# Expert steps of a fused two-layer block: the transposes of the next token rows move from in front of the gate and up products to behind them

## The chip, the cores and the metric

The kernel runs on one core of one Trainium2 chip. The metric is the device time of one execution, in microseconds, as the median of several runs.

## The reference, cut to what matters

Two transformer-like layers work on `x` of 4 x 512 tokens with 512 features. Layer 0 adds an mLSTM cross attention and a mixture of experts; layer 1 adds a sigmoid attention and a gated feed-forward network. The change touches only the mixture of experts:

```python
scores = sigmoid(x @ router_w.T)                      # 16 experts
_, topk_idx = top_k(scores + e_bias[None, :], 4)      # 4 of them per token
combine = zeros((T, E)).at[arange(T)[:, None], topk_idx].add(topk_w)
def step(acc, xs):
    gu_w, d_w, c = xs
    gu = x @ gu_w.T                                   # 512 -> 2 x 192
    g, u = split(gu, 2, axis=1)
    y = silu(g) * u @ d_w.T                           # 192 -> 512
    return (acc + c[:, None] * y, None)
routed, _ = scan(step, zeros_like(x), (gate_up_proj, down_proj, combine.T))
shared = silu(x @ shared_gate_w.T) * (x @ shared_up_w.T) @ shared_down_w.T
return routed + shared
```

## The kernel before

**Stages.** The kernel runs five stages one after the other on all engines: mLSTM attention (to about 300 us), routing, the experts (about 380 to 860 us), the sigmoid attention, and the feed-forward network (from about 1030 us to the end). `stage_end` is the barrier between two.

**Tiles and halves.** In the expert stage the tokens stand in tiles of 256 rows, and each tile belongs to one expert. The first 8 tiles are all 2048 tokens through the shared expert; the other 47 are rows that were routed, gathered by token number. Each tile is worked in two halves of 128 rows, so there are 110 halves, u = 0 to 109. Products are made three times, with each float32 operand split into a rounded part (`_hi`) and the rest (`_lo`): `product3` issues hi x hi, hi x lo and lo x hi for each chunk of the contraction (lines 1458 to 1460).

**One step on each engine.** Every engine walks the same steps, one for each half u, in a loop with four steps in its body. Each engine has its own instruction list, written by hand, and works it strictly in order; semaphores tie them. In step u:

- PE (TensorE), before: `h_turn(u-1)` transposes the hidden values `hh` of the half before (2 matmuls into `pC`, L1603), `x_turn(u+1)` transposes the token rows `xr` of the next half (4 matmuls into `pA`, L1588), `gate_up(u)` makes the 12 gate and up products into `pB`, `down(u-1)` the 6 down products of the half before into `pD`.
- ACT (ScalarE): `h_split(u-1)` (h_hi, L892), `x_split(u+1)` (x_hi, L880, which waits for `x_turn(u+1)`), then, for routed tiles, one split of the weights of a tile ahead: in even steps `gu_split` (gu_hi, L868), in odd steps `dn_split` (dn_hi, L874); then `silu(u)` (sg, L886, which waits for `gate_up(u)`), and `y_keep(u-1)` (yo, L898).
- DVE (VectorE): `h_split(u-1)` (h_lo, L1263), `x_split(u+1)` (x_lo, L1252), `gate(u)` (hh, L1258), then for the shared halves the addition to X, and in odd routed steps `dn_split` (dn_lo, L1271).
- POOL (GpSimd): for each routed tile two indirect DMAs that gather its rows (L705), then the lo part of its gate and up weights (gu_lo, L685).
- SP (SyncE): the loads of the weights two tiles ahead (L509, L510) and one store of `yo` to `Ys` a half (L515).

Steps 14 to 107 are those in which ACT splits weights: 47 even ones with `gu_split` and 47 odd ones with `dn_split`. Steps 1 to 13, and 108, have an `x_turn` and no split. Two buffers (index u mod 2, or the tile's number mod 2) stand behind every tile named here.

Of the kernel before, what the change touches and what calls it, by code (L numbers as in the profile page):

```python
# [93 lines left out]
def done(n, credit=2):  # L94


    return n + 1 + credit
# [18 lines left out]
def build(nc, x, ctx, ctxT, Wi, bi, Wf, bf, ln_scale, router_wT, e_bias, gate_upT, downT,  # L116
          w_gateT, w_upT, w_downT, out):
    with ExitStack() as stack:
# [1326 lines left out]
        def _(pe):  # L1445
# [6 lines left out]
            def product3(out_, pairs, ready=()):  # L1452

                n = len(pairs)
                for c, ((ah, al), (bh, bl)) in enumerate(pairs):
                    if ready:
                        pe.wait_ge(*ready[c])
                    pe.matmul(out_, ah, bh, start=c == 0, stop=False)  # L1458
                    pe.matmul(out_, ah, bl, start=False, stop=False)  # L1459
                    ins = pe.matmul(out_, al, bh, start=False, stop=c == n - 1)  # L1460
                return ins
# [118 lines left out]
            def x_turn(i, k, routed=False):  # L1580
                u, q, wp = 4 * i + k, k % 2, k // 2 % 2
                if routed:
                    pe.wait_ge(row_gathered[wp][q], 16 * (i + k // 4 + 1 - SHARED_T // 2))
                else:
                    pe.wait_ge(xr_loaded[wp], 16 * (i + k // 4 + 1))
                pe.wait_ge(x_lo_e, done(u - 2))
                for c in range(KC):
                    ins = pe.transpose(pA[:, q, c * P:(c + 1) * P], xr[:, wp, q, c * P:(c + 1) * P], ident[:, :])  # L1588
                ins.then_inc(xT_e, 1)

            def gate_up(i, k):
                u, q, wp, n = 4 * i + k, k % 2, k // 2 % 2, 2 * i + k // 2
                pe.wait_ge(x_lo_e, done(u))
                pe.wait_ge(gw_lo, done(n))
                pe.wait_ge(hh_e, done(u - 2))
                product3(pB[:, q, 0:2 * FI], [((x_hi[:, q, c], x_lo[:, q, c]), (gu_hi[:, wp, c], gu_lo[:, wp, c])) for c in range(KC)]).then_inc(gu_e, 1)

            def h_turn(i, k):
                u, q = 4 * i + k, k % 2
                pe.wait_ge(hh_e, done(u))  # L1600
                pe.wait_ge(h_lo_e, done(u - 2))
                for c in range(2):
                    ins = pe.transpose(pC[0:FH, q, c * P:(c + 1) * P], hh[:, q, c * FH:(c + 1) * FH], ident[:, :])  # L1603
                ins.then_inc(hT_e, 1)

            def down(i, k, read_by):
                u, q, wp, n = 4 * i + k, k % 2, k // 2 % 2, 2 * i + k // 2
                pe.wait_ge(h_lo_e, done(u))
                pe.wait_ge(dw_lo, done(n))
                pe.wait_ge(read_by, done(u - 2))  # L1610
                product3(pD[:, q], [((h_hi[:, q, c], h_lo[:, q, c]), (dn_hi[:, wp, c], dn_lo[:, wp, c])) for c in range(2)]).then_inc(dn_e, 1)
# [3 lines left out]
            gate_up(0, 0)  # L1615
            def step(i, k, looped, read_by, next_routed):
                h_turn(i, k - 1)
                if looped or 4 * i + k + 1 < HALVES:
                    x_turn(i, k + 1, next_routed)
                gate_up(i, k)  # L1620
                down(i, k - 1, read_by)

            for i, k, looped in shared_steps(pe):
                step(i, k, looped, y_added, next_routed=False)
            for i, k, looped in border_steps():
                step(i, k, looped, y_added, next_routed=4 * i + k + 1 >= 2 * SHARED_T)
            pe.wait_ge(y_added, done(2 * SHARED_T - 1))
            for i, k, looped in routed_steps(pe):
                step(i, k, looped, y_e, next_routed=True)
# [113 lines left out]
```

## Time and profile before

| what | value |
|---|---|
| median of 3 runs | 1569.78 us (1566.78 to 1578.04) |
| the profiled execution, its own time | 1578.06 us |
| its span | 1576.3 us |
| mean granted TensorE clock | 0.871 of full speed |
| PE busy | 1349.7 us, 86% of the span |
| ACT busy | 568.9 us, 36% |
| DVE busy | 758.6 us, 48% |

The profiled execution is 8.3 us slower than the median and stands at the upper end of the runs. Busy shares are means over the five stages.

### The profile page before, as it was taken

To read this page: it belongs to the slowest core of one execution; us is meant where nothing else is said; L and a number is where in the kernel's file an instruction comes from. 1 tells how busy PE (TensorE), PEld (TensorE's weight loads), DVE (VectorE), ACT (ScalarE), POOL (GpSimd) and SP (SyncE) were. 2 spreads that over 40 slices of the span, in tenths; PEclk is the share of its full clock that TensorE was granted. 3 is DMA by queue.
4 is the path that set the end of the run, shared out by engine and by line. 5 is a ranking of instruction groups with operands and counts; after the bars stand their busy time and mean duration, and the time that the engine had idled before them with its cause. 6 is when DMAs were issued, how large, how long until landed. Compare 5 with 4: busy or idle time off the path is not lost.

```text
span 1576.3 us, 21686 instructions
## 1 busy us (share of the span) xinstructions
PE 1349.7 (86%) x7311; PEld 1159.0 (74%) x7311; DVE 758.6 (48%) x1318; ACT 568.9 (36%) x962; POOL 660.2 (42%) x387
## 2 busy tenths in 40 slices
PE   6479992814999999999997277879999999999998
PEld 2279992813988889888886155668888888888886
DVE  5266668587554444444443798652222222222222
ACT  1444441211356666666665243332122121221211
POOL 0066663220057677677764777213131331322311
PEclk9755555555999999999999598889999999999999
DMA  6185521120258888778886755121010110100002
GB/s 225 51 228 149 153 77 62 53 81 14 80 174 259 257 265 262 247 257 263 259 254 211 231 162 186 40 81 38 4 41 0 40 40 0 40 0 0 0 27 80
DMA packets 82416, 192.66 MB, mean 122 GB/s; under 512 B 10976, under 2 KB 27360, under 8 KB 82368
## 3 DMA queue, kind: packets, MB, share of 16 engines
q1 hardware_dynamic: 69728, 150.60, 29.7%
q0 software_dynamic: 12640, 41.43, 8.7%
q8 instruction: 29, 0.48, 0.1%
q14 instruction: 19, 0.16, 0.0%
HBM read 158.44 MB, written 33.55 MB: 122 GB/s over the span
## 4 chain that ended last, share of the span: by engine, by line
PE 72%; DVE 12%; DMA 6%; issue 3%; POOL 3%; ACT 2%; SPq 1%; DVEq 0%; ACTq 0%; POOLq 0%
PE pB L1458 8%; PE pB L1459 8%; PE pB L1460 8%; PE pB L1530 5%; PE pD L1458 4%; PE pD L1460 4%; PE pD L1459 4%; PE pA L1458 4%; PE pA L1460 4%; PE pA L1459 4%; PE pA L1588 2%; DMA dn_raw<-downT 2%; POOL G L722 2%; DVE X L1312 2%; PE pC L1458 2%
## 5 line engine op out<-in xcount | busy, mean ns | idle before, releaser
L748 POOL TENSOR_TENSOR fh_lo<-fh,fh_hi 128x512 fp32r<-128x512 f32 x64 | 81.6, 1297 | 399.2 <-ACT fh_hi L991 399.2
L685 POOL TENSOR_TENSOR gu_lo<-gu_raw,gu_hi 128x1536 fp32r<-128x1536 f32 x49 | 171.1, 3493 | 136.2 <-ACT gu_hi L868 136.2
L1417 DVE TENSOR_TENSOR fh<-fsg,pB 128x512 f32<-128x512 f32 x64 | 44.0, 688 | 320.5 <-ACT fsg L987 320.5
L987 ACT ACTIVATE fsg<-pA 128x512 f32<-128x512 f32 x64 | 38.4, 600 | 403.6 <-PE pB L1460 403.6
L705 POOL DMA_INDIRECT xr<-Xt,rowtok x94 | 120.4, 1281 | 125.7 <-PE pA L1588 104.6
L1458 PE MATMUL pB<-gu_hi,x_hi 128*128 128x384 f32 x440 | 159.9, 363 | 0.6 <-DVE x_lo L1252 0.6
L1459 PE MATMUL pB<-gu_lo,x_hi 128*128 128x384 f32 x440 | 149.9, 341 | 0.0
L1460 PE MATMUL pB<-gu_hi,x_lo 128*128 128x384 f32 x440 | 149.5, 340 | 0.0
L1258 DVE TENSOR_TENSOR hh<-sg,pB 128x192 f32<-128x192 f32 x110 | 39.0, 354 | 140.8 <-ACT sg L886 140.8
L1458 PE MATMUL pA<-f_hi,w_hi 128*128 128x512 f32 x256 | 100.0, 391 | 0.0
L1460 PE MATMUL pA<-f_hi,w_lo 128*128 128x512 f32 x256 | 99.7, 389 | 0.0
L1459 PE MATMUL pB<-f_lo,w_hi 128*128 128x512 f32 x256 | 99.7, 389 | 0.0
L1460 PE MATMUL pB<-f_hi,w_lo 128*128 128x512 f32 x256 | 99.7, 389 | 0.0
L1458 PE MATMUL pB<-f_hi,w_hi 128*128 128x512 f32 x256 | 99.6, 389 | 0.0
L1459 PE MATMUL pA<-f_lo,w_hi 128*128 128x512 f32 x256 | 99.6, 389 | 0.0
L1530 PEld LDWEIGHTS pB<-v,Cm 128*128 128x128 f32 x512 | 95.8, 292 | 4.7 <-issue 4.7
L1530 PE MATMUL pB<-v,Cm 128*128 128x33 f32 x512 | 95.6, 363 | 4.3 <-DVE Cm L1091 4.0
L1263 DVE TENSOR_TENSOR h_lo<-pC,h_hi 96x256 fp32r<-96x256 f32 x110 | 46.2, 420 | 87.1 <-ACT h_hi L892 87.1
L880 ACT ACTIVATE x_hi<-pA 128x512 fp32r<-128x512 f32 x110 | 65.7, 597 | 60.7 <-PE pA L1588 58.7
L898 ACT ACTIVATE yo<-pD 128x512 f32<-128x512 f32 x94 | 56.1, 596 | 87.3 <-PE pD L1460 87.1
L1458 PE MATMUL pD<-dn_hi,h_hi 96*128 96x512 f32 x220 | 86.1, 391 | 1.2 <-DVE h_lo L1263 1.2
L722 POOL DMA_INDIRECT G<-Ys,slot x64 | 71.8, 1122 | 35.5 <-issue 18.1
(261 smaller groups left out, 3409.3 us busy)
## 6 DMA issues: line engine op xcount, KB each, us to landing
gu_raw<-gate_upT SPq DMA_DIRECT2D x49, 768.0 KB, 5.4
Ys<-yo SPq DMA_DIRECT2D x94, 256.0 KB, 3.4
dn_raw<-downT SPq DMA_DIRECT2D x49, 384.0 KB, 6.7
Mb<-M_dram SPq DMA_DIRECT2D x8, 2048.0 KB, 10.8
X<-x SPq DMA_DIRECT2D x4, 1024.0 KB, 11.4
ctxTb<-ctxT SPq DMA_DIRECT2D x4, 1024.0 KB, 12.9
cx<-ctx SPq DMA_DIRECT2D x16, 256.0 KB, 4.4
WQb<-W_dram SPq DMA_DIRECT2D x16, 256.0 KB, 5.6
```

The lines of the kernel that those rows point to most:

```text
L685: pool.tensor_tensor(gu_lo[:, p], gu_raw[:, p], gu_hi[:, p].bitcast(F32), ALU.subtract).then_inc(gw_lo, 1)
L705: pool.indirect_dma_start(out=xr[:, p, q, :], out_offset=None, in_=Xt, in_offset=bass.IndirectOffsetOnAxis(ap=rowtok[:, r:r + 1], axis=0)) ...
L722: pool.indirect_dma_start(out=G[:, i, k, :], out_offset=None, in_=Ys, in_offset=bass.IndirectOffsetOnAxis(ap=slot[:, t, k:k + 1], axis=0)) ...
L748: pool.tensor_tensor(fh_lo[:, k % 2, j], fh[:, j], fh_hi[:, k % 2, j].bitcast(F32), ALU.subtract).then_inc(fh_lo_ready, 1)
L880: act.activation(flat(x_hi[:, q]), pA[:, q], ACT.Copy).then_inc(x_hi_e, 1)
L898: act.activation(yo[:, q], pD[:, q], ACT.Copy).then_inc(y_e, 1)
L1263: dve.tensor_tensor(flat(h_lo[:, q]), pC[0:FH, q, 0:2 * P], flat(h_hi[:, q]).bitcast(F32), ALU.subtract).then_inc(h_lo_e, 1)
L1417: dve.tensor_tensor(fh[:, j], fsg[:, j], pB[:, j], ALU.mult).then_inc(fh_ready, 1)
L1458: pe.matmul(out_, ah, bh, start=c == 0, stop=False)
L1459: pe.matmul(out_, ah, bl, start=False, stop=False)
L1460: ins = pe.matmul(out_, al, bh, start=False, stop=c == n - 1)
L1530: ins = pe.matmul(pB[:, h // 8, h % 8 * V1:(h % 8 + 1) * V1], Cm[:, p, h], v1[:, p, h], start=c == 0 and h % 8 == 0, stop=True, skip_group ...
```

## The change

In each step PE issues `gate_up(u)` first and `x_turn(u+1)` after it; before, it was the other way round. Nothing else is changed: no wait, no buffer, and no line of another engine.

```diff
             def step(i, k, looped, read_by, next_routed):
                 h_turn(i, k - 1)
+                gate_up(i, k)
                 if looped or 4 * i + k + 1 < HALVES:
                     x_turn(i, k + 1, next_routed)
-                gate_up(i, k)
                 down(i, k - 1, read_by)
```

On PE, in one step of the loop over the shared tiles (those of the routed loop are moved alike), `pC<-ident,hh` is `h_turn`, `pA<-ident,xr` is `x_turn`, the rows into `pB` are gate and up products (12 of them, shortened here) and the rows into `pD` down products:

```order
 L1603 MATMUL pC<-ident,hh 96x128 x2
-L1588 MATMUL pA<-ident,xr 128x128 x4
 L1593 REGISTER_ALU
...
 L1459 MATMUL pB<-gu_lo,x_hi 128x384
 L1460 MATMUL pB<-gu_hi,x_lo 128x384
+L1588 MATMUL pA<-ident,xr 128x128 x4
 L1458 MATMUL pD<-dn_hi,h_hi 128x512
```

The four transposes now stand between the last gate and up product and the first down product.

On ACT, in two steps of the routed loop, an odd one and an even one, the rows are the same before and after the change:

```order
L892 ACTIVATE h_hi<-pC 96x256
L880 ACTIVATE x_hi<-pA 128x512
L874 ACTIVATE dn_hi<-dn_raw 96x1024
L886 ACTIVATE sg<-pB 128x192
L898 ACTIVATE yo<-pD 128x512
L892 ACTIVATE h_hi<-pC 96x256
L880 ACTIVATE x_hi<-pA 128x512
L868 ACTIVATE gu_hi<-gu_raw 128x1536
L886 ACTIVATE sg<-pB 128x192
L898 ACTIVATE yo<-pD 128x512
```

Nothing moved here: `x_hi`, which waits for `x_turn`, and the split of the weights still stand ahead of `sg`, the silu.

## Rows read from the trace of the kernel before

**Rows 1.** The page: busy us of each engine (share of the span), instructions.

```profile
PE 1349.7 (86%) x7311; PEld 1159.0 (74%) x7311; DVE 758.6 (48%) x1318; ACT 568.9 (36%) x962; POOL 660.2 (42%) x387
```

**Rows 2.** Windows of the routed steps: busy us of each engine, clock, DMA share, GB/s.

```profile
700.00:800.00 100.00, 98.45 (x567) 89.80 (x566) 48.43 (x83) 66.97 (x118) 71.58 (x36) 1.00 0.81 259
```

**Rows 3.** Timeline, PE, one undisturbed step: start us, us, instruction.

```profile
703.45 0.38 PE L1603 MATMUL pC<-ident,hh 128*96 128x128 f32 x2
703.67 0.60 PE L1588 MATMUL pA<-ident,xr 128*128 128x128 f32 x4
...
704.03 0.42 PE L1458 MATMUL pB<-gu_hi,x_hi 128*128 128x384 f32 x1
...
706.22 0.39 PE L1458 MATMUL pD<-dn_hi,h_hi 96*128 96x512 f32 x1
...
707.59 0.38 PE L1603 MATMUL pC<-ident,hh 128*96 128x128 f32 x2
```

**Rows 4.** Timeline, a step where ACT came late, and the start of the next.

```profile
550.63 1.49 ACT L868 ACTIVATE gu_hi<-gu_raw 128x1536 fp32r<-128x1536 f32 x1 [1.34 <-PE pB L1460]
...
552.02 0.31 ACT L886 ACTIVATE sg<-pB 128x192 f32<-128x192 f32 x1
...
552.37 0.35 DVE L1258 TENSOR_TENSOR hh<-sg,pB 128x192 f32<-128x192 f32 x1 [2.35 <-ACT sg L886]
...
552.77 0.42 PE L1603 MATMUL pC<-ident,hh 128*96 128x128 f32 x2 [0.84 <-DVE hh L1258]
...
553.23 0.38 ACT L892 ACTIVATE h_hi<-pC 96x256 fp32r<-96x256 f32 x1 [0.41 <-PE pC L1603]
...
553.67 0.60 ACT L880 ACTIVATE x_hi<-pA 128x512 fp32r<-128x512 f32 x1
...
554.16 1.05 ACT L874 ACTIVATE dn_hi<-dn_raw 96x1024 fp32r<-96x1024 f32 x1
...
554.30 0.69 DVE L1252 TENSOR_TENSOR x_lo<-pA,x_hi 128x512 fp32r<-128x512 f32 x1 [0.23 <-ACT x_hi L880]
```

**Rows 5.** Timeline, DVE, two instructions back to back.

```profile
494.25 0.35 DVE L1258 TENSOR_TENSOR hh<-sg,pB 128x192 f32<-128x192 f32 x1 [1.14 <-ACT sg L886]
...
494.52 1.22 DVE L1271 TENSOR_TENSOR dn_lo<-dn_raw,dn_hi 96x1024 fp32r<-96x1024 f32 x1
```

**Rows 6.** Timeline, DVE: `hh` of halves 13 and 107.

```profile
443.24 0.35 DVE L1258 TENSOR_TENSOR hh<-sg,pB 128x192 f32<-128x192 f32 x1 [1.15 <-ACT sg L886]
...
848.59 0.35 DVE L1258 TENSOR_TENSOR hh<-sg,pB 128x192 f32<-128x192 f32 x1 [1.13 <-ACT sg L886]
```

**Rows 7.** PE's waits, 440 to 858 us: total us, times, longest.

```profile
PE pC L1603 <- DVE hh L1258: 8.9, 11, 2.0
```

**Rows 8.** Timeline, PE: the longest wait of the stage, and the next step.

```profile
655.21 0.63 PE L1603 MATMUL pC<-ident,hh 128*96 128x128 f32 x2 [1.96 <-DVE hh L1258]
...
661.01 0.38 PE L1603 MATMUL pC<-ident,hh 128*96 128x128 f32 x2
```

**Rows 9.** Timeline, PE: the second longest wait.

```profile
500.48 0.42 PE L1603 MATMUL pC<-ident,hh 128*96 128x128 f32 x2 [1.20 <-DVE hh L1258]
```

**Rows 10.** Windows, columns as in rows 2; the clock stands third from the end.

```profile
500.00:510.00 10.00, 9.38 (x56) 8.45 (x57) 4.42 (x8) 6.78 (x13) 7.25 (x4) 1.00 0.72 227
...
656.00:657.00 1.00, 1.00 (x6) 1.00 (x5) 0.42 (x1) 0.53 (x2) 1.00 (x1) 0.50 1.03 215
...
965.00:970.00 5.00, 3.59 (x14) 1.92 (x12) 4.90 (x10) 3.13 (x5) 4.09 (x4) 1.00 0.67 188
```

**Rows 11.** Tile view of dn_raw, then of xr: issue to landing.

```profile
DMA to landing us min/median/max: 5.4/6.5/9.0
...
DMA to landing us min/median/max: 3.3/4.6/6.9
```

**Rows 12.** Timeline, SP: a store and the load of weights behind it.

```profile
496.05 0.35 SPq L515 DMA_DIRECT2D Ys<-yo  x1
...
498.08 0.36 SPq L509 DMA_DIRECT2D gu_raw<-gate_upT  x1
```

## The prediction

> **What bounds the kernel now.** I read the page first: PE is the busiest engine, 86% of the span, far ahead of the others [rows 1]. That is a mean over five stages, so I went to windows of the expert stage: from 700 to 800 us PE is busy 98.45 us of 100, at the full clock, while ACT has 67 and DVE 48 [rows 2]. The stage is PE's as long as PE finds its inputs ready.
>
> The timeline gives the length of a step. From one `h_turn` to the next PE takes 707.59 - 703.45 = 4.14 us, made of 0.22 us (`h_turn`), 0.36 us (`x_turn`, 703.67 to 704.03), 2.19 us (`gate_up`, to 706.22) and 1.37 us (`down`) [rows 3]. The real steps are a bit longer. `hh` of half 13 starts at 443.24 and that of half 107 at 848.59 [rows 6]: 405.35 us for 94 steps, 4.31 a step, so 405.35 - 94 x 4.14 = 16 us of this stretch is lost in late steps. PE's waits show for whom: for `hh`, 8.9 us in 11 waits [rows 7]. Of the rest, one slow step, below, has 1.7 us; what is left I can't name.
>
> Where such a wait occurs, the chain behind it is plain to see [rows 4]: ACT was late with the split of weights `gu_hi` (550.63), so the silu `sg` behind it started only at 552.02, `hh` at 552.37, and `h_turn` at 552.77, after 0.84 us of idle PE. So PE's step depends on a loop through ACT: `gate_up(u)`, silu, `hh`, `h_turn(u)`. Today the loop is short, since ACT has done `x_hi` and the split of weights while PE makes the gate and up products, and the silu finds ACT free.
>
> **What the change does to PE's own list.** No instruction is added or removed; the 24 matmuls of a step and its waits stay. By itself the new order costs nothing: 0.22 + 2.19 + 0.36 + 1.37 is still 4.14 us. It even gives something. Between the last gate and up product and `h_turn(u)` there now lie `x_turn` and `down`, 0.36 + 1.37 = 1.73 us instead of 1.37, so `hh` may come 0.36 us later than before without stopping PE. If nothing else moved, most of the waits for `hh` would shrink or go.
>
> **What it does to ACT's list.** This is the term that decides. ACT's list is not changed, and in it `x_hi` of half u+1 stands ahead of the split of weights and of the silu of half u. `x_hi` needs `x_turn(u+1)`, which PE now issues after `gate_up(u)`. So ACT waits idle through the products with `x_hi`, and then the weights' split and the silu, the latter ready for long, queue behind it. I count from the start of `h_turn(u-1)` as 0.
>
> Start of `x_turn`: 0.22 + 2.19 = 2.41. Its end: + 0.60 [rows 3] = 3.01. An idle ACT starts 0.04 us after the end of PE's transposes: `h_turn` 552.77 + 0.42 = 553.19, `h_hi` at 553.23 [rows 4]. So `x_hi` at 3.05. The next instruction on ACT follows at 0.49 us (`x_hi` 553.67, `dn_hi` 554.16) [rows 4]: 3.54.
>
> *Even steps.* `gu_hi` at 3.54; the silu 1.39 us later (550.63 to 552.02) = 4.93; `hh` 0.35 later (552.37) = 5.28; `h_turn(u)` 0.40 later (552.77) = 5.68 [rows 4]. PE is through its own list at 4.14, so the step grows by 1.54 us.
>
> *Odd steps.* `dn_hi` at 3.54. How soon the silu can follow it no row shows, since it always waits for PE there; the bounds are its own 1.05 us, and 1.05 less the 0.10 us by which the silu starts ahead of the end of `gu_hi` (1.49 against 1.39) [rows 4]. I take 0.96, the nearest row being that one: silu at 4.50, `hh` at 4.85, `h_turn` at 5.25. The step grows by 1.11 us (1.20 by the other bound).
>
> A pair of steps is 5.68 + 5.25 = 10.93 us instead of 8.28. There are 47 pairs, steps 14 to 107: 47 x 10.93 = 513.7 us. I set that against the 405.35 us that the same 94 steps took, not against 94 x 4.14, because the late steps of before lose their cause: what made `gu_hi` late was mostly weights that landed late, and there is now slack for them. Term: **+108.4 us**.
>
> *Steps without a split* (1 to 13, and 108: 14 of them). ACT has `x_hi` at 3.05 and the silu at 3.54, which alone would be in time. But DVE too has `x_lo` ahead of `hh`: it starts 0.63 after `x_hi` (553.67 to 554.30) [rows 4], at 3.68, and lasts 0.69. An instruction right behind another starts 0.08 us before its end (494.52 against 494.25 + 0.35) [rows 5], so `hh` is at 4.29 and `h_turn` at 4.69. That is 0.55 a step, 14 x 0.55 = **+7.7 us**. In the routed steps `x_lo` ends at 4.37, ahead of the silu, and costs nothing.
>
> **What else moves, and costs nothing.** `down(u-1)` needs `h_lo(u-1)`, which follows `h_turn(u-1)` by about 1.5 us (552.77, `h_hi` 553.23, `h_lo` 0.4 after that for 0.42); it is called at 2.77, later than before. `gate_up(u+1)` needs `x_lo(u+1)`, done at 4.37, and starts at 5.5 or later. If these covers were gone, each would cost PE what it is late, with nothing behind to hide it. `y_keep` now stands behind a later silu (4.93 + 0.22 = 5.15, 0.60 long), so SP stores and, strictly in order behind the store, loads the weights of two tiles ahead later. From the store to the load it is 2.03 us [rows 12], and a load lands 6.5 us after its issue, 9.0 at the worst [rows 11]. In the new step the load goes out at about 2.3, its second half at 2.9, and has landed by 12 even at the worst; it is wanted two steps later, by `gu_hi` at 10.93 + 3.54 = 14.5. The gathers on POOL wait for `x_turn` too, but POOL is busy until then with `gu_lo` of the tile before, and their rows, landing 6.9 us after issue at the worst [rows 11], are wanted more than a pair of steps later. Moving ahead of `x_turn` on PE's queue costs the gathers nothing.
>
> **Sum.** 108.4 + 7.7 = +116 us. On the profiled execution that makes 1578.06 + 116 = 1694 us; on the median 1569.78 + 116 = 1686. The two differ by 8 us, and I can't tell in which stage. If it is late weights in the expert stage, they disappear in the new step and 1694 is right for all runs; if it is elsewhere, 1686. I take 1690.
>
> **Rivals.**
>
> *The clock falls (12%).* After the wait of 1.96 us at 655.21 PE ran at half clock: 0.50 in the window from 656 to 657 [rows 10], and the step lasted 661.01 - 655.21 = 5.80 us [rows 8], 1.66 too long. After the wait of 1.20 us at 500.48 the clock stayed at 1.00 [rows 9, 10]. The new steps have gaps between these: 1.54 us less the 0.16 by which a down product's record runs beyond the next issue (0.39 against 0.23), so 1.4 us in even steps and 1.0 in odd. For a steady clock speaks that from 965 to 970 us PE was busy 3.59 of 5 us, 72%, at 1.00 [rows 10], while the new pair has 8.28 + 0.3 of 10.93, 79%. Against it: these gaps come in every step, not once in ten. As a mechanism of this kernel: every even step that trips it costs 1.66 us, since the gate and up products stretch and nothing behind them has slack. All 47 would give 1690 + 78 = 1768 us, one in three 1716. The Trainium skill has a rule to this effect (TensorE: Matmul & The Clock Gate, "A second HAM failure mode: psum-queue depth-cycling"): a kernel in which PE goes idle briefly between groups of matmuls, often enough, swings between the two clocks. By that rule the forecast's 1690 would be too low; the one row here of a gap close to the new ones, 1.20 us, doesn't bear it out, the one of 1.96 us does.
>
> *ACT's chain is shorter than I count (5%).* If the split of weights did not hold back the silu, each routed step would be like the shared ones, +0.55: 108 x 0.55 = 59, less the 16 us of late steps, 1570 + 43 = about 1613 us. Against it stands the row itself: `sg` 1.39 us behind `gu_hi` on ACT [rows 4].
>
> *Not slower (3%).* The move only adds cover for `h_turn`: the waits of 8.9 us for `hh` [rows 7] shrink and the kernel ends at about 1561 to 1565 us. It decides at the point where `hh` is ready within 1.73 us of the last gate and up product. From the rows it needs, with `x_hi` alone ahead of the silu, 0.60 + 0.04 + 0.49 + 0.35 + 0.40 = 1.9 us even if DVE is free, so the point is missed in every kind of step. It could only be met if ACT took the silu ahead of `x_hi`, and its list says otherwise.
>
> **How the numbers follow.** The forecast has 80%, the clock 12%, the shorter chain 5%, not slower 3%. The forecast's own range: the base of 1686 to 1694, the bounds of the odd steps (47 x 0.09 = 4 us), and errors of 0.1 us in a step that I read off single rows (10 us): 1672 to 1708. The range for 8 in 10 takes in the clock falling in up to one even step in three: 1672 to 1722. About 1% (16 us) is what a measurement of this kernel can tell from no change. Only the last rival is not slower by that: faster by over 1% 0.01, within 1% 0.02, slower 0.97.
>
> **What the new profile would show.** PE's waits for `hh` in about every step, some 1.4 us in even and 1.0 us in odd ones; ACT idle before `x_hi` until `x_turn`, about once a step; hardly any wait of `gu_hi` for a landing; `hh` of half 13 and half 107 about 514 us apart; the clock at 1.00 in between; all other stages unchanged. The prediction would be wrong if the clock column showed 0.50 in many places there, if `sg` began before `x_hi` had run, or if the waits sat on `x_lo` or on a DMA.

## The result and the profile after

The changed kernel takes 1699.96 us (median of 4 runs, 1690.32 to 1707.15), against 1568.28 us for the kernel before (4 runs, 1563.47 to 1578.04): 1.084 times as long, 95% interval 1.0794 to 1.0885. That is 132 us more where 116 were worked out and 1690 us forecast. The profiled execution took 1707.15 us, its span is 1705.3 us, 129.0 more than before.

The page of the changed kernel shows PE busy for 26 us more in sum, and for less of the span, against 86% in [rows 1]:

```profile
PE 1375.6 (81%) x7311; PEld 1148.7 (67%) x7311; DVE 752.6 (44%) x1318; ACT 564.9 (33%) x962; POOL 628.1 (37%) x387
```

In the window of 100 us of the routed steps, PE falls from 98.45 us busy [rows 2] to 79.97, all other engines fall with it, and the clock is 0.97 (columns as in rows 2):

```profile
700.00:800.00 100.00, 79.97 (x416) 67.67 (x417) 35.08 (x62) 49.76 (x89) 48.41 (x27) 0.97 0.60 193
```

`hh` of halves 13 and 107, on DVE's timeline, are 536.92 us apart instead of the 405.35 us of [rows 6]; the stage holds the whole difference (the stretch from half 0 to half 109 grows by 138 us, the others together are 9 us shorter):

```profile
443.42 0.34 DVE L1258 TENSOR_TENSOR hh<-sg,pB 128x192 f32<-128x192 f32 x1
...
980.34 0.35 DVE L1258 TENSOR_TENSOR hh<-sg,pB 128x192 f32<-128x192 f32 x1 [0.47 <-ACT sg L886]
```

PE's waits from 443 to 983 us (total, times, longest) answer to [rows 7], which had 8.9 us in 11. Now there is one in each of the 94 steps:

```profile
PE pC L1603 <- DVE hh L1258: 104.1, 94, 1.4
```

The timeline of an odd step and the even one behind it, `h_turn` at 701.26 to the silu of half 60 at 711.43, shows the chain:

```profile
701.26 0.42 PE L1603 MATMUL pC<-ident,hh 128*96 128x128 f32 x2 [1.29 <-DVE hh L1258]
...
703.64 0.60 PE L1588 MATMUL pA<-ident,xr 128*128 128x128 f32 x4
...
704.27 0.60 ACT L880 ACTIVATE x_hi<-pA 128x512 fp32r<-128x512 f32 x1 [2.17 <-PE pA L1588]
...
704.77 1.05 ACT L874 ACTIVATE dn_hi<-dn_raw 96x1024 fp32r<-96x1024 f32 x1
...
705.72 0.32 ACT L886 ACTIVATE sg<-pB 128x192 f32<-128x192 f32 x1
...
706.07 0.35 DVE L1258 TENSOR_TENSOR hh<-sg,pB 128x192 f32<-128x192 f32 x1 [0.47 <-ACT sg L886]
...
706.48 0.42 PE L1603 MATMUL pC<-ident,hh 128*96 128x128 f32 x2 [0.86 <-DVE hh L1258]
...
708.92 0.60 PE L1588 MATMUL pA<-ident,xr 128*128 128x128 f32 x4
...
709.56 0.60 ACT L880 ACTIVATE x_hi<-pA 128x512 fp32r<-128x512 f32 x1 [2.24 <-PE pA L1588]
...
710.05 1.48 ACT L868 ACTIVATE gu_hi<-gu_raw 128x1536 fp32r<-128x1536 f32 x1
...
711.43 0.32 ACT L886 ACTIVATE sg<-pB 128x192 f32<-128x192 f32 x1
```

ACT sits idle for 2.2 us until the transposes end, then does `x_hi` and the split of weights, and only then, at 705.72 in the odd step, the silu. The last of its products was issued at 703.46, ahead of `x_turn`. PE waits 0.86 us behind the odd step and about 1.3 us behind the even one.

### The profile page after: what moved, and what is told of

It reads as the page before. It is cut to its first block, busy times and chain, and to the rows that moved or that the text cites. A ratio compares the mean times of both kernels' runs of the same rounds, so it can differ in the third digit from the quotient of the medians.

```text
span 1705.3 us, 21686 instructions
## 1 busy us (share of the span) xinstructions
PE 1375.6 (81%) x7311; PEld 1148.7 (67%) x7311; DVE 752.6 (44%) x1318; ACT 564.9 (33%) x962; POOL 628.1 (37%) x387
## 4 chain that ended last, share of the span: by engine, by line
PE 67%; DVE 14%; ACT 9%; issue 7%; DMA 1%; POOL 1%; ACTq 1%; SPq 0%; DVEq 0%; POOLq 0%
PE pB L1458 9%; PE pB L1459 9%; PE pB L1460 9%; PE pB L1530 4%; PE pA L1458 4%; PE pA L1459 4%; PE pA L1460 4%; PE pA L1588 3%; PE pC L1603 3%; ACT gu_hi L868 3%; ACT dn_hi L874 2%; DVE hh L1258 2%; DVE X L1312 2%; ACT sg L886 2%; PE pD L1458 2%
## 5 line engine op out<-in xcount | busy, mean ns | idle before, releaser
L1252 DVE TENSOR_TENSOR x_lo<-pA,x_hi 128x512 fp32r<-128x512 f32 x110 | 76.1, 692 | 270.4 <-ACT x_hi L880 270.4
L1459 PE MATMUL pB<-gu_lo,x_hi 128*128 128x384 f32 x440 | 154.9, 352 | 0.0
L1460 PE MATMUL pB<-gu_hi,x_lo 128*128 128x384 f32 x440 | 154.7, 351 | 0.0
L705 POOL DMA_INDIRECT xr<-Xt,rowtok x94 | 89.7, 954 | 132.8 <-PE pA L1588 112.9
L1603 PE MATMUL pC<-ident,hh 128*96 128x128 f32 x220 | 46.5, 293 | 111.3 <-DVE hh L1258 109.1
L1603 PEld LDWEIGHTS pC<-ident,hh 128*96 128x96 f32 x220 | 18.9, 126 | 158.4 <-DVE hh L1258 115.1
L1458 PE MATMUL pD<-dn_hi,h_hi 96*128 96x512 f32 x220 | 95.7, 435 | 1.2 <-DVE h_lo L1263 1.2
L1458 PEld LDWEIGHTS pB<-gu_hi,x_hi 128*128 128x128 f32 x440 | 86.8, 197 | 9.1 <-DVE x_lo L1252 1.0
L1530 PE MATMUL pB<-v,Cm 128*128 128x33 f32 x512 | 89.2, 348 | 4.4 <-DVE Cm L1091 4.1
L1530 PEld LDWEIGHTS pB<-v,Cm 128*128 128x128 f32 x512 | 89.5, 275 | 4.8 <-ACT v L806 3.6
```

The lines of the kernel that those rows point to most:

```text
L705: pool.indirect_dma_start(out=xr[:, p, q, :], out_offset=None, in_=Xt, in_offset=bass.IndirectOffsetOnAxis(ap=rowtok[:, r:r + 1], axis=0)) ...
L1252: dve.tensor_tensor(flat(x_lo[:, q]), pA[:, q], flat(x_hi[:, q]).bitcast(F32), ALU.subtract).then_inc(x_lo_e, 1)
L1530: ins = pe.matmul(pB[:, h // 8, h % 8 * V1:(h % 8 + 1) * V1], Cm[:, p, h], v1[:, p, h], start=c == 0 and h % 8 == 0, stop=True, skip_group ...
```

## The experiments

Seven kernels try the theory itself, two repeat a pair of them, and three look for the late steps of the kernel before. "13 to 107" is the time between `hh` of these two halves in the profiled execution. Ratios are against the runs of the kernel before on the same chip, whose medians were 1564.5 to 1571.1 us.

| run | median us | ratio, 95% interval | 13 to 107, us |
|---|---|---|---|
| before | 1568.28 | 1 | 405.4 |
| after | 1699.96 | 1.084 (1.0794 to 1.0885) | 536.9 |
| silu first on ACT | 1619.1 | 1.0326 (1.0275 to 1.0378) | 448.0 |
| silu first on ACT, hh first on DVE | 1580.17 | 1.0086 (1.0048 to 1.0124) | 414.4 |
| split of weights behind silu | 1621.57 | 1.0361 (1.0292 to 1.0431) | 448.2 |
| hh first on DVE only | 1791.93 | 1.1482 (1.1421 to 1.1544) | 620.3 |
| all behind silu and hh | 1584.14 | 1.015 (1.0099 to 1.0202) | 412.6 |
| x_turn midway | 1594.18 | 1.015 (1.0111 to 1.0189) | 427.0 |
| filled gaps, first | 1695.47 | 1.0851 (1.0795 to 1.0906) | 522.7 |
| after, again | 1703.07 | 1.0863 (1.0824 to 1.0903) | 535.5 |
| filled gaps, again | 1696.69 | 1.0837 (1.0795 to 1.0879) | 523.1 |
| old PE, split behind silu | 1583.19 | 1.01 (1.0063 to 1.0136) | 418.0 |
| old PE, gathers first | 1583.91 | 1.0087 (1.0052 to 1.0122) | 417.3 |
| old PE, both | 1552.35 | 0.989 (0.9845 to 0.9934) | 390.5 |

### The silu first on ACT

PE keeps its new order; on ACT:

```diff
                 h_split(i, k - 1)
-                if looped or 4 * i + k + 1 < HALVES:
-                    x_split(i, k + 1)
...
                 silu(i, k)
+                if looped or 4 * i + k + 1 < HALVES:
+                    x_split(i, k + 1)
```

> PE's new order, and on ACT the silu of half u (with the split of weights ahead of it) now stands ahead of x_hi of half u+1; DVE's list is left as it is, with x_lo ahead of hh. Theory A (the silu was held behind x_hi and the split on ACT's list): what is left is the wait behind x_lo on DVE, 0.55 us in each of 108 steps, so 1568 + 59 less the 16 us of late steps = about 1611 us, 1605 to 1620, and PE's waits for hh near 0.5 us each. Theory B (the transposes cost time behind the products by themselves, whatever ACT's list): the time stays near 1700. Theory C (x_lo on DVE is what holds hh back in all steps): near 1700 too.

Measured 1619.1 us, inside the span of theory A: 81 of the 132 us are gone without touching PE, so theories B and C fall. The timeline of this kernel shows what is left: DVE does `x_lo` ahead of `hh`, and PE waits 0.29 us.

```profile
700.38 0.69 DVE L1252 TENSOR_TENSOR x_lo<-pA,x_hi 128x512 fp32r<-128x512 f32 x1 [2.33 <-ACT x_hi L880]
...
700.99 0.34 DVE L1258 TENSOR_TENSOR hh<-sg,pB 128x192 f32<-128x192 f32 x1
...
701.39 0.42 PE L1603 MATMUL pC<-ident,hh 128*96 128x128 f32 x2 [0.29 <-DVE hh L1258]
```

### The silu first on ACT, and hh first on DVE

As above, and on DVE:

```diff
                 h_split(i, k - 1)
+                gate(i, k)
                 if looped or 4 * i + k + 1 < HALVES:
                     x_split(i, k + 1)
-                gate(i, k)
```

> As the run before, and on DVE hh now stands ahead of x_lo. Theory A: PE's waits for hh go. The next to come late is x_lo for gate_up of the next half: it ends at 4.37 us of the step, and PE wants it at 4.36, so steps of 4.2 to 4.3 us and a kernel of 1560 to 1580 us, the same as before the change within 1%. Theory B: near 1700 still.

Measured 1580.17 us, at the upper end of what was expected and 0.9% above the kernel before. Undisturbed steps take 4.20 to 4.46 us, as expected or a little longer. PE's waits for `hh` are gone (1.6 us in 3 waits). The name of what comes late next isn't settled. The products start 0.45 us behind `h_turn` here, where the changed kernel has 0.20 to 0.32. `x_lo` ended at 703.41 + 0.69 = 704.10, but the profile puts the gap down to "issue", PE's own sequencer (16.5 us in 65 gaps of this kind), and to `x_lo` only 1.7 us in 4 waits:

```profile
703.41 0.69 DVE L1252 TENSOR_TENSOR x_lo<-pA,x_hi 128x512 fp32r<-128x512 f32 x1 [0.34 <-ACT x_hi L880]
...
703.89 0.38 PE L1603 MATMUL pC<-ident,hh 128*96 128x128 f32 x2
...
704.31 0.19 PEld L1458 LDWEIGHTS pB<-gu_hi,x_hi 128*128 128x128 f32 x1 [0.29 <-issue]
704.34 0.41 PE L1458 MATMUL pB<-gu_hi,x_hi 128*128 128x384 f32 x1
```

With PE's new order and lists on ACT and DVE that fit it, some 120 of the 132 us come back. The other 12 to 14 us stay, and whether PE's order costs them or the new lists do is open: no run has these lists with PE's old order.

### The split of weights behind the silu

ACT keeps `x_split` first and does `gu_split` or `dn_split` after the silu:

```diff
                     x_split(i, k + 1)
+                silu(i, k)
                 if routed and k % 2 == 1 and (looped or 2 * i + (k + 1) // 2 < ETILES) and not kept(i, (k + 1) // 2):
                     dn_split(i, (k + 1) // 2)
                 if routed and k % 2 == 0 and (looped or 2 * i + (k + 2) // 2 < ETILES):
                     gu_split(i, (k + 2) // 2)
-                silu(i, k)
```

> PE's new order; on ACT x_hi stays ahead of the silu, and the split of weights (gu_hi, dn_hi) goes behind the silu. It takes the split's 1.39 and 0.96 us out of the chain and leaves x_hi in it. Theory A: x_hi at 3.05, silu at 3.54, and x_lo on DVE decides: h_turn at 4.69, about 0.55 us a step, 1605 to 1620 us, like the run with the silu first. If instead the split of weights has nothing to do with it, the time stays near 1700.

Measured 1621.57 us, and 448.2 us between halves 13 and 107, within 0.2 us of the run with the silu first. Either way out of the chain ends at the same next bound, `x_lo` on DVE. It came 2 us above the expected span. Its steps are 4.62 to 4.96 us and not 4.69 throughout, the longest at the start of the loop's body (below).

### hh first on DVE only

The edit on DVE alone, in the changed kernel.

> The changed kernel, with hh ahead of x_lo on DVE and ACT's list left as it is. Theory A (ACT holds the silu): hh doesn't get earlier in routed steps, but x_lo of the next half now waits behind it, from about 5.55 to 6.24 us of an even step where PE wants it at 5.9: 0.3 to 0.45 us more in each of 94 steps, less 0.5 us in the 14 without a split, 1725 to 1740 us. Theory C (x_lo on DVE holds hh): faster, near 1610 us.

Measured 1791.93 us. The sign was right and theory C falls, but the size was missed by over 50 us. Undisturbed even steps are 6.23 us and odd ones 5.63, which is the upper end of what was expected, about 0.45 us each; beyond that the clock fell 36 times between 445 and 1001 us. The stretch from half 13 to 107 is 83.4 us longer than in the changed kernel: 94 x 0.45 = 42, and 27 falls more, at the 1.54 us of a fall that is worked out below, another 42. Its clock was 0.89 in the window of 400 us, and PE waited at two places of a step from 443 to 850 us, for `hh` and then for `x_lo`:

```profile
500.00:900.00 400.00, 315.68 (x1445) 262.05 (x1445) 114.03 (x211) 170.26 (x300) 162.03 (x91) 0.89 0.51 168
```

```profile
PE pC L1603 <- DVE hh L1258: 66.6, 60, 1.4
...
PE pB L1458 <- DVE x_lo L1252: 17.3, 60, 0.4
```

### x_turn in the middle of the products

PE's four transposes stand behind six of the twelve products:

```diff
-                product3(pB[:, q, 0:2 * FI], [((x_hi[:, q, c], x_lo[:, q, c]), (gu_hi[:, wp, c], gu_lo[:, wp, c])) for c in range(KC)]).then_inc(gu_e, 1)
+                for c in range(KC):
+                    if c == KC // 2 and between is not None:
+                        between()
+                    pe.matmul(pB[:, q, 0:2 * FI], x_hi[:, q, c], gu_hi[:, wp, c], start=c == 0, stop=False)
...
-                gate_up(i, k)
-                if looped or 4 * i + k + 1 < HALVES:
-                    x_turn(i, k + 1, next_routed)
+                more = looped or 4 * i + k + 1 < HALVES
+                gate_up(i, k, (lambda: x_turn(i, k + 1, next_routed)) if more else None)
```

> The changed kernel with x_turn in the middle of the gate and up products, behind six of the twelve. Theory A (the time goes by when x_hi can start): x_turn is 1.1 us earlier but the silu is free only 0.36 us later, so x_hi at 1.95, even steps 4.58 us, odd 4.15, steps without a split 4.14: 47 x 0.45 = 21 us over the plain list, less some of the late steps of before, 1575 to 1592 us. Rival (behind the first product or not is what counts, as with a cost of going from products to transposes): near 1700 us.

Measured 1594.18 us, 2 above the span. With `x_turn` and `x_hi` about 1 us earlier, even steps went from 5.73 to 4.69 us and odd ones from 5.20 to 4.16: one us of step for one us of delay, down to PE's own 4.14. The expected steps would make 47 x (4.58 + 4.15) = 410 us from half 13 to 107, and it is 427. Even steps are 0.11 us longer than expected (5 us), and each step at the start of the loop's body takes 4.53 us instead of 4.15 (8 us); the rest is the border of the two loops and some late steps. The rival, a cost of going from products to transposes, would have left it near 1700.

### All behind the silu and hh

ACT does `h_hi`, silu, `x_hi`, split of weights; DVE does `hh` ahead of `x_lo`.

> PE's new order; ACT: h_hi, silu, x_hi, then the split of weights; DVE: hh ahead of x_lo. Nothing is ahead of the silu that can be late. Theory A: like the run with both lists changed, without its late steps: 1552 to 1568 us, so at or a little under the kernel before.

Measured 1584.14 us, above the span by 16 and no better than the run with the split ahead of the silu. The late steps did shrink (412.6 us against 414.4 from half 13 to 107), but all steps keep the 4.20 to 4.48 us of that run, and this was left out of the expectation. `gu_lo`, which begins later now, adds waits of its own (7.3 us in 24).

### The gaps filled

In the changed kernel PE makes six matmuls more a step, read by nobody:

```diff
                 down(i, k - 1, read_by)
+                for _ in range(6):
+                    pe.matmul(pC[:, k % 2, 256:512], x_hi[:, k % 2, 0], gu_hi[:, k // 2 % 2, 0, 0:256], start=True, stop=True)
```

> The changed kernel, with six further matmuls of 256 columns (into an unused part of a bank, their result is read by nobody) behind down in each step, to fill part of the gap in which PE waits for hh. They take some 0.7 us, less than the shortest gap of 0.86 us in routed steps, but the steps without a split (gap under 0.5 us) may get up to 0.3 us longer, 4 us in all. If the gaps bring the clock down (nine falls in the trace, 1.53 us each), the falls go and the time is 1700 - 14 + 4 = about 1690 us. If the falls have nothing to do with the gaps, they stay, and the time is 1700 to 1706.

> The changed kernel unaltered, once more, to stand beside the kernel with the filling matmuls under the same runs of before: 1690 to 1707 us.

> The kernel with six filling matmuls a step, beside the changed kernel on the same chip. Its trace had no fall of the clock in the expert stage, and 14.2 us less between hh of halves 13 and 107; the first 13 steps took 3.0 us more. So 11 us less than the changed kernel beside it. If the gain isn't there in the times, between 0 and 3 us.

The windows from 500 to 900 us of the changed kernel and of the filled one (second pair):

```profile
500.00:900.00 400.00, 321.20 (x1687) 270.76 (x1688) 139.34 (x246) 198.98 (x351) 189.17 (x106) 0.97 0.62 196
```

```profile
500.00:900.00 400.00, 370.08 (x2160) 328.89 (x2159) 142.90 (x253) 204.29 (x361) 193.32 (x108) 1.00 0.64 201
```

The changed kernel had nine falls in the expert stage in its first trace and eight in the second, the filled one none in both of its traces, and the stretch from half 13 to 107 shrank by 14.2 and 12.4 us. PE does 28% more matmuls in the window and is sooner done. That filling the gaps takes the falls away is shown in the traces. In the times the gain is smaller and not clear of noise. The first filled run took 1695.47 us, between the 1690 of one answer and the 1700 to 1706 of the other. The second pair has 1703.07 against 1696.69 us, 6 where 11 were expected, with intervals that overlap.

### Where the late steps of before came from

Three runs leave PE's order as it was. In the first, ACT does the split of weights behind the silu (the same edit as above, in the kernel before).

> The kernel before (transposes in front of the products) with the split of weights behind the silu on ACT. It tests what the late steps of before come from: weights that land late hold gu_hi, and the silu behind it. If so, most of the 16 us of late steps goes: 1552 to 1562 us. Rival: the late weights hold the next step's h_hi instead, and the time stays at 1568 within 5 us.

Measured 1583.19 us, 1.0% slower: both answers missed. The wait of `gu_hi` for weights fell from 15.6 us in 17 waits to 1.0 us in 4, but PE now waited for gathered rows. `gu_hi` came later in its step (3.19 us behind `h_turn` instead of 1.52), so `gu_lo` on POOL did too, and the gathers stand behind it:

```profile
PE pA L1588 <- DMA xr<-Xt,rowtok: 16.5, 24, 1.6
```

In the second, only POOL is changed, with the gathers of the next tile ahead of `gu_lo`:

```diff
+            gather_tile(SHARED_T)
             for n in range(SHARED_T, ETILES):
-                gather_tile(n)
+                if n + 1 < ETILES:
+                    gather_tile(n + 1)
                 gu_split(n)
```

> The kernel before with only POOL's change: the gathers of the next tile ahead of gu_lo. PE didn't wait for rows before, so nothing is to be won there; gu_lo comes up to 1.1 us later and is still in time. 1560 to 1572 us, the same within 1%. If the earlier gathers get in the way of the loads of weights, gu_hi comes late more often and it is slower.

Measured 1583.91 us, 0.9% slower. The last sentence of the expectation holds: `gu_hi` waited for weights 31.7 us in 30 waits, against 15.6 us in 17 before, with the silu behind it (the line numbers of this kernel are two higher).

```profile
ACT gu_hi L870 <- DMA dn_raw<-downT: 31.7, 30, 2.5
```

The third has both edits.

> PE's old order, the split of weights behind the silu on ACT as in the run that came out slower, and on POOL the gathers of the next tile ahead of gu_lo. In that run PE waited for gathered rows, 16.5 us in 24 waits, since gu_lo began later and the gathers stood behind it. If that is why it was slower, these waits go and the time falls from 1583 to about 1567 or less; the late weights no longer touch the silu, so it may end at 1550 to 1560. Rival: gu_lo, now behind the gathers, comes late for the products, and the time stays above 1575.

Measured 1552.35 us, 0.989 times the kernel before (0.9845 to 0.9934). From half 13 to half 107 it takes 390.44 us, 4.154 a step, so beside the border of the two loops (1.3 us) PE's own list is all that is left. The same wait is down to two:

```profile
ACT gu_hi L870 <- DMA dn_raw<-downT: 0.7, 2, 0.5
```

This is the fastest of all kernels here, with PE's transposes in front of the products as they were.

## Why the prediction held, and where it missed

**The chain through ACT** held to a tenth of a microsecond. Worked out from single rows of before: `x_hi` 3.05 us after `h_turn`, seen 704.27 - 701.26 = 3.01; silu in the odd step at 4.50, seen 4.46; odd step 5.25, seen 5.19 to 5.22; even step 5.68, seen 5.71 to 5.76. The pair was worked out as 10.93 us, and away from the start of the loop's body it is 10.91 to 10.97. Four runs (the silu first, with and without `hh` first, the split behind the silu, `x_turn` midway) came within about 2 us of the spans that this arithmetic gave; the one with all behind and the one with `hh` first only missed theirs by 16 and 52 us, for what is said there.

**The odd step's silu** had no row of before. 0.96 us behind `dn_hi` was taken; the row shows 705.72 - 704.77 = 0.95.

**Late weights lose their hold**: no wait of `gu_hi` for a landing is left in the changed kernel. The loads land within 7.3 us of their issue (compare the 9.0 us of [rows 11]), and the `gu_hi` that needs them starts 11.2 us or more after it, so the slack of over 2 us that was worked out is there:

```profile
DMA to landing us min/median/max: 5.0/5.4/7.3
```

**Steps without a split**: +0.55 us each was worked out. The timeline has `x_hi`, silu, `x_lo`, `hh` in the order and at the distances taken:

```profile
423.40 0.60 ACT L880 ACTIVATE x_hi<-pA 128x512 fp32r<-128x512 f32 x1 [2.29 <-PE pA L1588]
...
423.89 0.32 ACT L886 ACTIVATE sg<-pB 128x192 f32<-128x192 f32 x1
...
424.03 0.69 DVE L1252 TENSOR_TENSOR x_lo<-pA,x_hi 128x512 fp32r<-128x512 f32 x1 [2.47 <-ACT x_hi L880]
...
424.64 0.35 DVE L1258 TENSOR_TENSOR hh<-sg,pB 128x192 f32<-128x192 f32 x1
```

From step 2 to 13 the twelve steps took 56.85 us instead of 49.59, 0.61 more each. Step 1 took 0.9 us less than before and step 108 0.5 us more, so these 14 steps cost 6.8 us where 7.7 were worked out. The stage itself began 6 us earlier than in the profiled execution of before (`hh` of half 0 at 381.6 instead of 387.8 us). No run ties that to the change: over the fourteen traces of this study this start lies anywhere from 374.3 to 387.8 us, and it may be a part of the 8 us by which that execution stood above its median.

**The term of 47 x 10.93 = 513.7 us was too small by 23.2 us.** Two things were not in it. First, the start of the loop's body, every fourth step: there the odd step took 5.57 to 5.62 us instead of 5.20. All engines jump back there, and each hand-over is slower: at 711.78, from `hh` to `h_turn` 0.49 us instead of 0.41, from `h_turn` to the first product 0.32 instead of 0.20, from `x_turn` to `x_hi` 0.72 instead of 0.63, from the silu to `hh` 0.44 instead of 0.35. Step 105 has the same instructions but stands behind the loop, and it took 5.19 us:

```profile
964.31 0.35 DVE L1258 TENSOR_TENSOR hh<-sg,pB 128x192 f32<-128x192 f32 x1 [0.90 <-ACT sg L886]
...
969.50 0.35 DVE L1258 TENSOR_TENSOR hh<-sg,pB 128x192 f32<-128x192 f32 x1 [0.47 <-ACT sg L886]
```

Before, PE had 0.4 us in hand and these delays stayed hidden (4.23 and 4.05 us in turn); in a chain with no slack each counts, 12 undisturbed ones x 0.4 = 5 us. Second, the clock. In nine of these steps it fell and they took 7.14 to 7.17 us: 9 x 1.95 = 17.5 us, of which the fall itself is 9 x 1.54 = 14. The border between the two loops, step 17, adds 1.3. Sum 23.5.

The steps 56 to 57, on PE, then the windows of that stretch and of one like it without a fall:

```profile
688.45 0.42 PE L1603 MATMUL pC<-ident,hh 128*96 128x128 f32 x2 [1.37 <-DVE hh L1258]
```

```profile
687.96:695.10 7.14, 6.06 (x24) 5.21 (x24) 1.47 (x3) 2.71 (x6) 5.19 (x3) 0.76 0.63 205
711.78:717.40 5.62, 4.53 (x24) 3.74 (x24) 1.47 (x4) 2.72 (x6) 5.17 (x3) 1.00 0.59 182
```

**The whole kernel.** The stage grew by 138 us, and the other stages of that execution were together 9 us shorter, which no run ties to the change. So it is in part luck that the kernel's +132 us came as near to the +116 worked out: what the sum describes, the expert stage, missed by 22.

**The clock as a rival.** It was given 12% and a price of 1.66 us a fall, in any even step's gap. It came beside the forecast and not in place of it: the mechanism is there and the price was 1.54, but in this trace it trips only behind the gap at the loop's start (1.35 to 1.37 us), in nine of 21 places, and never behind the 1.29 us of the other even steps. Why in these nine of the 21 is open. The length of one gap does not settle it: at the border of the two loops PE waited 2.26 us in the first trace of the changed kernel, and the clock stayed at 1.00 behind it, while 2.17 us at the same place brought it to 0.50 in the second:

```profile
461.25 0.42 PE L1603 MATMUL pC<-ident,hh 128*96 128x128 f32 x2 [2.26 <-DVE X L1278]
```

```profile
453.86 0.42 PE L1603 MATMUL pC<-ident,hh 128*96 128x128 f32 x2 [2.17 <-DVE X L1278]
```

The forecast counted a steady clock, and in this it missed. The number of falls may also differ between executions: of the four runs, those of 1690.32 and 1693.25 us have a mean granted clock of 0.892 and 0.889, those of 1706.67 and 1707.15 us 0.882 and 0.881, but only the last has a trace. The Trainium skill's rule weighed there (TensorE: Matmul & The Clock Gate, "A second HAM failure mode: psum-queue depth-cycling") is borne out by these nine falls and by their absence once the gaps are filled.

**The other two rivals** fell. The silu waited for the split in every routed step (1.38 us behind `gu_hi`, 710.05 to 711.43), and the extra cover for `h_turn` was of no use.

## What to carry to other kernels

Where every engine works a fixed list, moving a producer on one engine moves its consumer on another, and all that stands behind the consumer in that list; read the other lists before pricing the move. Here a reordering that is free on PE cost 8%, and 120 of the 132 us came back once ACT's and DVE's lists were put in the same order. When a prefetch is late, try its position on all the engines it passes together: each of two such moves alone cost 1%, and both together gained 1.1%.

## What the runs showed of the hardware

- Short gaps in every step can bring TensorE's clock from 2.4 to 1.2 GHz (1.00 to 0.50 granted): nine falls with gaps of about 1.36 us every fourth step, 36 with two waits in most steps, none when the waits for `hh` were filled down to 0.7 us at most. A fall cost 1.54 us.
- In the first filled run PE waited for `hh` 34.6 us in 68 waits, where the changed kernel waited 104.1 us in 94, and the 28% more matmuls didn't slow the stage as a whole (half 0 to 109 in 594.5 us instead of 605.3, second pair), though they made its steps without a split about 0.1 us longer:

```profile
PE pC L1603 <- DVE hh L1258: 34.6, 68, 0.7
```

- The start of a loop's body costs about 0.4 us in a chain of hand-overs between three engines (5.57 to 5.62 us against 5.20), and nothing as long as the busiest engine has that much in hand (4.23 and 4.05 us in turn in the kernel before, 2 x 4.14).
